# Feed-forward: norm vectors and scaled output in PSUM, one bank for aligned rows and output, POOL's two large products around the next variance

### What does this kernel compute?

```python
x = x + tanh(g_xattn[0]) * aligned(ctx, layernorm(x))        # rows of ctx, added up along a path
x = x + tanh(g_ffn[0]) * ffn(layernorm(x))

def ffn(x):                                                  # D = 256, H = 1024
    h = layernorm(x) * ln1_g + ln1_b
    h = bitlinear(h, w1, b1)                                 # rows rounded to 8 bits, weights to -1, 0, 1
    h = gelu(h)
    h = layernorm(h) * ln2_g + ln2_b
    return bitlinear(h, w2, b2)
```

### What does the change do?

The norm vectors g1 and c1 are copied to PSUM bank 0 once, and `center1` and `affine1` read them there. The product of the aligned rows moves from bank 0 to the right half of bank 7, beside the output of `down`, and new waits keep the two apart. The scaled output `out1` moves from SBUF into the bank of a hidden product that has been read, with a wait in `up`. The small product in `factors` takes the weight scale as a scalar operand. On POOL, `affine2` is split, and `rstd2` of the next tile runs between the two parts.

```diff
@@ -871,7 +871,7 @@
         return [arena.take(parts, cols, dtype) for _ in range(2)]
     h, hq, hqT = pair(D), pair(D, BF16), arena.take(P, D, BF16)
     z, w, zq, zqT = pair(HID), pair(HID), pair(HID, BF16), arena.take(P, HID, BF16)
-    out1 = arena.take(P, D)
+    g1_ps, c1_ps = m.bank(0)[:, 0, 0:D], m.bank(0)[:, 0, D:2 * D]
     mask = m.late.take(S, TQ)
     half_mask = m.late.take(S, TQ)
     junk = m.late.take(P, HID, BF16)
@@ -887,7 +887,7 @@
 
 
 
-    names = ("start mhalf mask E x1 st1 mv1 v1 r1 t1 h am1 inv1 sc1 f1 hr hq T1 hqT Z z g neg2 sq2 v2 r2 "
+    names = ("start vectors mhalf mask E x1 st1 mv1 v1 r1 t1 h am1 inv1 sc1 f1 hr hq T1 hqT Z z g neg2 sq2 v2 r2 "
              "t2 n2 h2 am2 inv2 sc2 f2 zr zq T2 zqT Y y x2").split()
     q = {n: sem(n) for n in names}
 
@@ -933,14 +933,17 @@
                 wait(q["v2"], t + 1)
                 pool.tensor_tensor(r2[p], r2[p], m.power[:, 0:1], ALU.pow).then_inc(q["r2"], 1)
 
-            def affine2(t, p):
+            def affine2_scale(t, p):
 
                 wait(q["t2"], t + 1)
                 pool.tensor_tensor(w[p], w[p], g2, ALU.mult).then_inc(q["n2"], 1)
+
+            def affine2_shift(t, p):
+
                 wait(q["n2"], t + 1)
                 pool.tensor_tensor(w[p], w[p], c2, ALU.add).then_inc(q["h2"], 1)
 
-            pipeline(pool, [(rstd1, 0), (mean2, 3), (rstd2, 3), (affine2, 4)], TILES, HEAD)
+            pipeline(pool, [(rstd1, 0), (mean2, 3), (affine2_scale, 4), (rstd2, 3), (affine2_shift, 4)], TILES, HEAD)
 
         @block.scalar
         def _(act):
@@ -1001,7 +1004,8 @@
                 b = t // 2 if isinstance(t, int) else (t - p) // 2
                 wait(q["mask"], (t // 2 if isinstance(t, int) else b) + 1)
                 wait(q["x1"], t)
-                pe.matmul(m.bank(0)[:, 0, 0:D], mask[:, p * P:(p + 1) * P],
+                wait(q["y"], t - 6)
+                pe.matmul(m.bank(7)[:, 0, D:2 * D], mask[:, p * P:(p + 1) * P],
                           m.ctx[:, bass.ds(b, 1), :].rearrange("s b d -> s (b d)"), start=True, stop=True)\
                   .then_inc(q["E"], 1)
 
@@ -1016,6 +1020,7 @@
             def up(t, p):
                 wait(q["hqT"], t + 1)
                 wait(q["z"], t - 1)
+                wait(q["x2"], t - 4)
                 for n in range(2):
                     for k in range(KD):
                         mm = pe.matmul(m.bank(2 + 2 * p + n)[:, 0, :], hqT[:, k * P:(k + 1) * P],
@@ -1033,6 +1038,7 @@
             def down(t, p):
                 wait(q["zqT"], t + 1)
                 wait(q["y"], t)
+                wait(q["x1"], cap(t + 7))
                 for k in range(HT):
                     mm = pe.matmul(m.bank(7)[:, 0, 0:D], zqT[:, k * P:(k + 1) * P],
                                    m.w2T[:, k, :], start=(k == 0), stop=(k == HT - 1))
@@ -1044,6 +1050,9 @@
         def _(dve):
             wait = Waits(dve, sem("tick_dve"))
             dve.wait_ge(m.ld_ffn, 96)
+            dve.tensor_copy(g1_ps, g1).then_inc(q["vectors"], 1)
+            dve.tensor_copy(c1_ps, c1).then_inc(q["vectors"], 1)
+            dve.wait_ge(q["vectors"], 2)
 
             def path_mask(b):
 
@@ -1061,7 +1070,7 @@
 
             def add_aligned(t, p):
                 wait(q["E"], t + 1)
-                dve.scalar_tensor_tensor(work(t), m.bank(0)[:, 0, 0:D], m.tanh[:, 0:1], work(t),
+                dve.scalar_tensor_tensor(work(t), m.bank(7)[:, 0, D:2 * D], m.tanh[:, 0:1], work(t),
                                          ALU.mult, ALU.add).then_inc(q["x1"], 1)
 
             def stats1(t, p):
@@ -1085,18 +1094,18 @@
             def factors(t, p, k, inv, sc, f, wscale):
                 wait(q["inv" + k], t + 1)
                 dve.reciprocal(sc[p], inv[p]).then_inc(q["sc" + k], 1)
-                dve.tensor_tensor(f[p], inv[p], wscale, ALU.mult).then_inc(q["f" + k], 1)
+                dve.tensor_scalar(f[p], inv[p], wscale, None, ALU.mult).then_inc(q["f" + k], 1)
 
             def center1(t, p):
                 wait(q["r1"], t + 1)
                 wait(q["hq"], t - 1)
                 wait(q["z"], t - 1)
-                dve.scalar_tensor_tensor(h[p], work(t), mv1[p][:, 0:1], g1, ALU.subtract, ALU.mult)\
+                dve.scalar_tensor_tensor(h[p], work(t), mv1[p][:, 0:1], g1_ps, ALU.subtract, ALU.mult)\
                    .then_inc(q["t1"], 1)
 
             def affine1(t, p):
                 wait(q["t1"], t + 1)
-                dve.scalar_tensor_tensor(h[p], h[p], r1[p], c1, ALU.mult, ALU.add).then_inc(q["h"], 1)
+                dve.scalar_tensor_tensor(h[p], h[p], r1[p], c1_ps, ALU.mult, ALU.add).then_inc(q["h"], 1)
 
             def largest1(t, p):
                 wait(q["h"], t + 1)
@@ -1136,16 +1145,20 @@
             def factors2(t, p):
                 factors(t, p, "2", inv2, sc2, f2, m.wscale[:, 1:2])
 
+            def out1(p):
+
+                return m.bank(4 - 2 * p)[:, 0, 0:D]
+
             def add_out(t, p):
                 wait(q["Y"], t + 1)
                 wait(q["f2"], t + 1)
                 wait(q["x2"], t)
-                dve.scalar_tensor_tensor(out1, m.bank(7)[:, 0, 0:D], f2[p], b2,
+                dve.scalar_tensor_tensor(out1(p), m.bank(7)[:, 0, 0:D], f2[p], b2,
                                          ALU.mult, ALU.add).then_inc(q["y"], 1)
 
             def add_x2(t, p):
                 wait(q["y"], t + 1)
-                dve.scalar_tensor_tensor(work(t), out1, m.tanh[:, 2:3], work(t), ALU.mult, ALU.add)\
+                dve.scalar_tensor_tensor(work(t), out1(p), m.tanh[:, 2:3], work(t), ALU.mult, ALU.add)\
                    .then_inc(q["x2"], 1)
 
             path_mask(0)
```

### What does the profiler show before the change?

The page is one execution under the profiler, slowest core; times in us unless marked ns, Lnnn a source line. Parts: engine busy times, 40 slices in busy tenths (PEclk is TensorE's granted clock), DMA queues, the critical chain, the costliest instruction groups (busy, mean ns, idle before and its releaser), DMA issues. The chain is left out here.

```text
span 908.4 us, 14710 instructions
## 1 busy us (share of the span) xinstructions
PE 692.0 (76%) x4182; PEld 568.0 (63%) x4183; DVE 568.9 (63%) x1554; ACT 296.0 (33%) x513; POOL 313.7 (35%) x442
## 2 busy tenths in 40 slices
PE   4529952555555347999999998049999999999993
PEld 3414541222222226888888887049999999999992
DVE  4789988899999647787777762823333343333331
ACT  5675652576677623333333331000000000000000
POOL 5110000476667722221122101313444444444431
PEclk9958965555666559999999997569999999999997
DMA  6413205000000010000000001946666666666644
GB/s 217 129 21 50 48 10 178 30 1 1 0 0 1 0 49 1 13 24 24 13 23 25 18 18 41 311 169 190 181 191 179 174 174 179 181 190 188 184 118 109
DMA packets 62844, 83.01 MB, mean 91 GB/s; under 512 B 25945, under 2 KB 49705, under 8 KB 62601
## 3 DMA queue, kind: packets, MB, share of 16 engines
q1 hardware_dynamic: 52566, 65.89, 22.8%
q0 software_dynamic: 8448, 13.91, 7.8%
q10 hardware_dynamic: 1779, 2.60, 0.9%
HBM read 71.03 MB, written 13.46 MB: 93 GB/s over the span
## 5 line engine op out<-in xcount | busy, mean ns | idle before, releaser
L1917 PEld LDWEIGHTS banks<-arena,early 128*128 128x128 f32 x1248 | 147.0, 194 | 4.4 <-issue 2.5
L1917 PE MATMUL banks<-arena,early 128*128 128x128 f32 x1248 | 147.4, 277 | 1.9 <-DVE arena L1951 1.3
L1929 PE MATMUL banks<-late,arena 128*128 x624 | 141.2, 379 | 0.9 <-DVE arena L1959 0.9
L1929 PEld LDWEIGHTS banks<-late,arena 128*128 128x128 f32 x624 | 115.5, 190 | 15.4 <-issue 1.3
L1951 DVE TENSOR_TENSOR arena<-banks,arena 128x1024 f32<-128x1024 f32 x39 | 47.8, 1225 | 113.4 <-PE banks L1917 113.4
L1891 ACT ACTIVATE arena<-banks 128x256 f32<-128x256 f32 x39 | 15.0, 384 | 289.6 <-PE banks L1907 289.6
L1879 POOL DMA_INDIRECT sum_dram<-arena x39 | 62.1, 1591 | 27.9 <-POOL arena L1877 27.9
L1959 DVE TENSOR_TENSOR arena<-banks,keep 128x256 f32<-128x256 f32 x39 | 16.6, 425 | 70.1 <-PE banks L1929 70.1
L1870 POOL DMA_INDIRECT arena<-y_dram,arena x39 | 49.2, 1261 | 27.8 <-POOL arena L1868 27.8
L1285 POOL TENSOR_SCALAR keep<-keep 128x1 f32<-128x1 f32 x16 | 3.5, 218 | 130.3 <-DVE keep L1540 109.1
L1381 PE MATMUL banks<-late,arena 128*128 128x384 f32 x128 | 47.0, 512 | 1.2 <-DVE arena L1519 0.6
(11 more groups left out here) (294 smaller groups left out, 1408.7 us busy)
## 6 DMA issues: line engine op xcount, KB each, us to landing
early<-in_L_ffn_W_dram SPq DMA_DIRECT2D x39, 1024.0 KB, 6.6
late<-in_L_ffn_W_dram SPq DMA_DIRECT2D x8, 1024.0 KB, 11.9
sum_dram<-keep SPq DMA_DIRECT2D x17, 128.0 KB
keep<-in_x_dram SPq DMA_DIRECT2D x4, 512.0 KB, 10.3
arena<-in_L_ffn_w_dram POOLq DMA_DIRECT2D x2, 1024.0 KB, 7.2
y_dram<-keep SPq DMA_DIRECT2D x16, 128.0 KB, 1.7
out_dram<-sum_dram SPq DMA_DIRECT2D x4, 512.0 KB, 5.9
keep<-in_L_ffn_b_dram SPq DMA_DIRECT2D x1, 1024.0 KB, 4.8
```

The source lines that it names most:

```text
L1917: mm = pe.matmul(h_ps[:, j, :], w1[p][:, k, j * P:(j + 1) * P], xT[:, k * P:(k + 1) * P], start=(k == 0), stop=(k == KD - 1))
L1929: mm = pe.matmul(m.bank(5)[:, 0, 0:D], hT[p][:, k * P:(k + 1) * P], w2[:, bass.ds(of[2], 1), k, :].rearrange("p e d -> p (e d)"), start=(k ...
```

### What were the times without the change?

| | before |
|---|---|
| median of three runs (lowest to highest) | 909.66 us (909.41 to 912.61) |
| the profiled execution: its time, its span | 910.13 us, 908.4 us |
| first and last start of `hidden` (L1117), 16 tiles | 163.1 us, 299.9 us |
| first and last start of `add_x2` (L1148), 16 tiles | 192.4 us, 326.3 us |
| 190 to 310 us: VectorE busy | 108.87 us of 120 |
| 190 to 310 us: ScalarE, POOL busy | 84.69 us, 82.94 us |
| 190 to 310 us: TensorE busy, granted clock | 61.81 us, 0.61 |

### What was predicted before the run?

The prediction took VectorE to set the feed-forward's pace, partly by waiting for POOL's large products. A 27 us release, less 6 for masks and 1 for other waits, gave 20 us gained: 889.5 us forecast, range 879 to 900 us.

### What happened to the run time?

The edit saved 2.6% of the run time.

The changed kernel takes 887.33 us (median of 4 runs, 885.98 to 889.86), against 911.13 us for the kernel before (4 runs, the three of the table among them): a ratio of 0.9742, with a 95% interval of 0.9708 to 0.9776. The profiled execution's span is 884.6 us, 23.8 us less than before. The feed-forward holds all of it: the first `hidden` starts at 162.80 us (163.08 before) and the last `add_x2` at 302.34 us (326.29 before), 24.0 us earlier.

The account below looks back on a forecast made before the run.

Parts of the forecast that it names:

- VectorE sets the pace, and its excess is waiting, not work: Feed-forward: VectorE is busy 108.87 of 120 us, part of it operations with two SBUF tensors sitting out large POOL products.
- The sum: Whole kernel: released waiting less returns, 27 - 6 - 1 = 20 us gained.
- The release: Feed-forward: center1, affine1 and add_x2 no longer wait for POOL's products once one operand is in PSUM, 27 us in all.
- The 24 us of the stretch from 190 to 310 us: Excess of center1, affine1 and add_x2 against 0.46 us each in that stretch, to be released: 24 us.
- 3 us for the turns ahead of it: Feed-forward turns before 190 us: an estimated further 3 us of released waiting.
- The mask gives back 6 us: Mask behind center2: can sit out POOL's multiplication, about 1.8 us more each; 9 us if all five hit, 6 counted.
- 1 us for all other new waits: Tighter rings, such as the aligned rows' product waiting for add_out in shared bank 7: 1 us lost.
- POOL's order was counted as a mere condition: POOL's chain: without square's wait in it, POOL follows the shorter turn; no size given.

### Why was the prediction right, and which term was mis-sized?

The measured cause: in the kernel before, VectorE's operations with two tensors in SBUF stood still until POOL's large product beside them ended, 35.3 us in all over the 16 tiles (`center1` 7.6, `affine1` 10.9, `add_x2` 13.5, the product in `factors` 3.3). The change takes these away. It lets 7.5 us in at the mask and 3.3 us more at `center2`, and the scalar form in `factors` is 1.7 us more work. VectorE's busy time in the feed-forward fell by what is left, 22.8 us, its idle time by 1.2 us, and the feed-forward ends 24.0 us earlier.

Two parts of the change share this. With only the operands changed and POOL's order as before, the kernel took 895.15 us, against 910.47 us for the kernel before; with only POOL's order changed, 900.87 us; with both, 887.33 us. The operands are the larger part, 15.3 us alone; POOL's order is worth 9.6 us alone.

**VectorE sets the pace, and its excess is waiting, not work: right, but for the last turns.** The same operations take 0.47 us in the middle of a product once one operand lies in PSUM, against up to 2.6 us. The Trainium skill, "SBUF — State Buffer", section "Who interferes with whom", says that a VectorE instruction with two SBUF inputs contends with a GpSimd (POOL) instruction that reads SBUF, and that of two that contend the one issued later is fully blocked; this trace agrees, with 2.33 us instead of 0.48 for a mask behind a 2.38 us product. The sum also took it for granted that all released time reaches the end. With the operands alone it did not: 19.8 us less, net, was lost to such waits, and the feed-forward ended 15.5 us earlier.

**The release was counted as 27 us: too small.** The 24 us of the stretch from 190 to 310 us were right (23.8 measured), but 3 us for the turns ahead of it were too few: the two turns from 172.9 to 190 us lost 6 us, and a late `add_x2` at 315.3 us lost 1.8. The three operations that the prediction counted, `center1`, `affine1` and `add_x2`, lost 32.0 us over all tiles. The product in `factors` was not counted at all. It lost 3.3 us before, but put back alone into the changed kernel, in 128 x 1 elements, it costs far more: 898.06 us. What an operation loses depends on where POOL's products lie, so the loss of before is no price for the operand.

**The mask gives back 6 us: about right, 7.5 measured.** Four masks were held up 1.85 to 1.97 us each. With the mask made ahead of `center2`, nothing else changed, the kernel took 879.98 us, so this wait was on the path.

**1 us for all other new waits: fits the waits, but other returns were missed.** No wait for the aligned rows' product, which now shares a bank with the output, appears on VectorE, and its wait for the output's product grew from 6.4 to 7.6 us. What was missed is `center2`, which has one tensor only and lost 4.1 us instead of 0.8, and the 1.7 us of the scalar form.

**POOL's order was counted as a mere condition: the step that was incomplete.** The prediction said that taking ScalarE's square out of POOL's chain lets POOL follow the shorter turn, and gave it no term. Without the new order, `center2` meets the second product and loses 13.9 us, and the last turns wait for POOL: 7.8 us slower than with both halves. With the new order alone, VectorE loses 33.5 us to POOL's products, nearly the 36.0 of before, and still the feed-forward ends 9.2 us earlier, 6.8 of it over the last six tiles. There VectorE waited 4.5 us for POOL's second product before, and not at all with the new order alone; POOL's waits for ScalarE's square, 19.5 us between 190 and 310 us before, are gone from its list too. Beyond the time that VectorE is held up, the order moves the end by 6.7 us without the change of operands and by 4.1 us with it.

So 20 us were forecast from 27 - 6 - 1 where 35.3 - 7.5 - 3.3 - 1.7 + 1.2 = 24.0 was measured: a release too small by 8 us, returns too small by 4. That the two errors cancel in part is luck. And the release reached the end in full only together with POOL's new order, which the prediction named and gave no term.

### What carries over to other kernels?

When VectorE and POOL run side by side, look in the timeline for VectorE operations that take many times their usual duration and end just behind a POOL operation. Small ones count too: 128 x 1 elements took up to 1.70 us instead of 0.14. Give such an operation an operand in PSUM, or at 128 x 1 elements a scalar operand, or place it where POOL cannot run because it waits for VectorE, as the mask ahead of `center2`, which was worth 7 us by a swap of two stages. Price it by the phases that the changed kernel will have: with its operand in SBUF, `add_x2` was held up 13.5 us in the kernel before and 4.9 us in the new order.

### What did the hardware show that was not expected?

`center2` has a single tensor input and both ends in SBUF, and is held up all the same: 1.98 us against 0.81. So is the mask's first operation, of the same kind, in the changed kernel with POOL's order put back: 2.42 us against 0.34. `center2` is the operation that moves 128 x 1024 elements in 0.81 us where the maximum over as many takes 1.21 us. The maximum itself was never held up, though many began inside a product (L1088, below one of 128 x 256 elements). From the changed kernel's timeline:

```profile
175.52 2.36 POOL L944 TENSOR_TENSOR arena<-arena 128x1024 f32<-128x1024 f32 x1
175.61 0.42 DVE L1088 TENSOR_REDUCE arena<-arena 128x1 f32<-128x256 f32 x1
...
285.77 2.34 POOL L944 TENSOR_TENSOR arena<-arena 128x1024 f32<-128x1024 f32 x1
286.68 1.98 DVE L1134 TENSOR_SCALAR arena<-arena 128x1024 f32<-128x1024 f32 x1 [1.22 <-ACT arena L988]
```

The Trainium skill, "SBUF — State Buffer", section "Who interferes with whom", says that `tensor_scalar` can enter a mode that uses both ports and then contends with GpSimd, while `tensor_reduce` never does on this chip; both agree with these rows. The `tensor_scalar` operations of 128 x 1 elements kept 0.15 and 0.19 us inside a product.
